# A four-layer graph network: how layers are joined, and where the third layer's node sums, residuals and gathers stand

## The edit

- Third layer (`kind` 2): a step's edge products, messages and node sums go in the order products of tiles 0 and 1, sums of half 0, products of tiles 2 and 3, transposes, sums of half 1. The residual of half 1 leaves DVE: PE adds the node rows with a product by the identity (128x512) and ACT copies the sum out of PSUM. Result statistics come at the end of a DVE step, the scales that follow from them one step later, and the store one step later as well.
- POOL copies the index of a gather ahead of the selections, and in the third layer the gathers stand behind the selections. The first indices are copied together.
- The block between the second and the third layer goes; its loads, weights (`next_weights`) and mixing coefficients (`next_mix`) are made in the second layer's prologue, in memory that this layer leaves free.
- The type coefficients are made by DVE: 5 of 16 rounds at the start of the plan phase, 11 in the first layer's prologue.
- In all four layers the first windows are loaded from inside the prologue, and the first node rows are normalised and transposed inside it. DVE no longer waits for a layer's weights at its start.

```diff
+PICK_AT = 23904
+W2_AT = R1 * D
+assert W2_AT + C_END <= R0 * P
+EARLY_ROUNDS = 5
...
+        coef_1 = gx_flat[:, 0:TILES * R1]
+        pick_s = ctx.enter_context(nc.semaphore("pick"))
+
+        def pick_rounds(dve, first, last):
+
+            acc = coef_1.rearrange("p (t b) -> p t b", b=R1)
+            for r in range(first, last):
+                dve.wait_ge(pick_s, 4 * r + 1)
+                for b in range(R1):
+                    dve.tensor_scalar(chosen[:, :, b], kind16, float(r), types[:, r * R1 + b:r * R1 + b + 1],
+                                      ALU.is_equal, ALU.mult).then_inc(pick_s, 1)
+                dve.wait_ge(pick_s, 4 * r + 3)
+                for b in range(R1):
+                    dve.tensor_tensor(acc[:, :, b], acc[:, :, b], chosen[:, :, b], ALU.add).then_inc(pick_s, 1)
...
+                sp.dma_start(kind16, type16).then_inc(types_ld, 16)
+                sp.dma_start(types, base_w.broadcast_to([P, N_TYPE16 * R1])).then_inc(types_ld, 16)
...
+                dve.memset(coef_1, 0.0).then_inc(pick_s, 1)
+                dve.wait_ge(types_ld, 32)
+                pick_rounds(dve, 0, EARLY_ROUNDS)
...
                 def pool_program(pool):
+                    def copy_index(e):
+                        pool.tensor_copy(src_at[:, e.phase, :], src_of[:, bass.ds(e.value * J, J)]
+                                         ).then_inc(s["index"], 1)
+
+                    def next_index(e):
+                        if e.at_least(BUFS):
+
+                            wait_apart(pool, s["eh"], e.value * J - (BUFS - 1) * J)
+                            copy_index(e)
+
                     def gather(e):
                         a = e.phase
-                        if e.at_least(BUFS):
-
-                            wait_apart(pool, s["eh"], e.value * J - (BUFS - 1) * J)
-                        pool.tensor_copy(src_at[:, a, :], src_of[:, bass.ds(e.value * J, J)]).then_inc(s["index"], 1)
                         wait_apart(pool, s["index"], e.value - gathered + 1)
                         for k in range(J):
                             pool.indirect_dma_start(gx_[:, e.phase, k, :], None, x_in,
                                                     bass.IndirectOffsetOnAxis(src_at[:, a, k:k + 1], 0)
...
-                    def pick_type(r):
-                        acc = coef[:, 0:TILES * R1].rearrange("p (t b) -> p t b", b=R1)
-                        if r == 0:
-                            pool.wait_ge(s["types"], 32)
-                        pool.wait_ge(s["pick"], 4 * r + 1)
-                        for b in range(R1):
-                            pool.tensor_scalar(picked[:, :, b], kind16, float(r),
-                                               types[:, r * R1 + b:r * R1 + b + 1], ALU.is_equal,
-                                               ALU.mult).then_inc(s["pick"], 1)
-                        pool.wait_ge(s["pick"], 4 * r + 3)
-                        for b in range(R1):
-                            pool.tensor_tensor(acc[:, :, b], acc[:, :, b], picked[:, :, b],
-                                               ALU.add).then_inc(s["pick"], 1)
-
...
+                    for e in range(gathered, BUFS):
+                        copy_index(number(e))
                     for e in range(gathered, GATHERED):
+                        next_index(number(e))
                         gather(number(e))
...
                         if has(i, GATHERED):
+                            next_index(i.plus(GATHERED))
+                        if kind == 2 and has(i, 1):
+                            selections(pool, sel_made, s["ndone"], i.plus(1), 0, copied, fresh)
+                        if has(i, GATHERED):
                             gather(i.plus(GATHERED))
-                        if 0 in sel_on_pool and has(i, 1):
+                        if kind == 0 and has(i, 1):
                             selections(pool, sel_made, s["ndone"], i.plus(1), 0, copied, fresh)
                         if has(i, 1):
                             keep_rows(i.plus(1))
                         if 1 in sel_on_pool and has(i, 1):
                             selections(pool, sel_made, s["ndone"], i.plus(1), 1, copied, fresh)
-                        if kind == 0 and isinstance(i.value, int) and i.value < FIRST_STEPS:
-                            pick_type(i.value)
-                        if kind == 0 and isinstance(i.value, int) and FIRST_STEPS <= i.value < LAST:
-                            pick_type(i.value - (LAST - N_TYPE16))
                         if kind == 1 and i.at_least(1):
...
+                    def load_next_weights():
+
+                        sp.dma_start(prod[:, 1, 0:R2 * 4], sph.rearrange("p m c -> p (m c)")).then_inc(s["next_ld"], 16)
+                        sp.dma_start(cols_s, sph_cols).then_inc(s["next_ld"], 16)
+                        sp.dma_start(coef[:], attr).then_inc(s["next_ld"], 16)
+                        sp.wait_ge(s["next_zero"], 1)
+                        for k, w in enumerate((w0, w1)):
+                            sp.dma_start(spread[0:32, k, :], w.rearrange("u a w -> u (a w)")
+                                         ).then_inc(s["next_ld"], 16)
+                        for k, w in enumerate((w2, w3, w4)):
+                            for i in range(3):
+                                sp.dma_start(spread[32 + i:P:3, 2 + k, :],
+                                             w.rearrange("u a w -> u (a w)")).then_inc(s["next_ld"], 16)
+
                     for i in range(NODES_AHEAD):
                         load_nodes(number(i))
-                    if kind == 0:
-                        sp.dma_start(kind16, type16).then_inc(s["types"], 16)
-                        sp.dma_start(types, base_w.broadcast_to([P, N_TYPE16 * R1])).then_inc(s["types"], 16)
+                    if kind == 1:
+                        load_next_weights()
                     for e in range(LEAD):
                         load_kinds(number(e + 2))
                         store_messages(sp, s["msg"], ms, number(e), row_w)
-                    for i in range(AHEAD):
-                        load_rows(sp, s["ndone"], ms, wl, number(i), row_w)
+                        if 2 <= e < 2 + AHEAD:
+                            load_rows(sp, s["ndone"], ms, wl, number(e - 2), row_w)
...
+                        if kind != 1 and i.at_least(stored):
+                            store(i.plus(-stored))
                         if has(i, LEAD):
                             store_messages(sp, s["msg"], ms, i.plus(LEAD), row_w)
...
+                    def bring_result(i, c):
+                        if i.at_least(BUFS):
+
+                            act.wait_ge(st[i.phase], i.lap * 16)
+                        act.wait_ge(s["ndone"], i.value * 2 + (c + 1))
+                        act.activation(res[:, i.phase, c * J:(c + 1) * J, 0:D],
+                                       psum[:, 5 + c, :].rearrange("p (j d) -> p j d", j=J),
+                                       ACT.Copy).then_inc(s["res1"], 1)
...
+                        if kind == 0 and 1 <= e.value <= 2:
+                            root_half(act, "n", NT, e.plus(-1))
                         edge_messages(e)
                         edge_evacuate(e.plus(1))
+                        if dense and e.value == 1:
+                            node_relu(number(0))
+                        if dense and e.value == 2:
+                            node_evacuate(number(0), 0)
+                            node_evacuate(number(0), 1)
                         if kind == 2:
...
-                        for i in range(2):
-                            root_half(act, "n", NT, number(i))
-                    if dense:
-                        node_relu(number(0))
-                        node_evacuate(number(0), 0)
-                        node_evacuate(number(0), 1)
                     def body(i):
                         if kind == 2:
                             if has(i, LEAD):
-                                edge_messages(i.plus(LEAD))
+                                edge_messages(i.plus(LEAD), (0, 1))
+                            if has(i, LEAD):
+                                edge_messages(i.plus(LEAD), (2, 3))
                             if has(i, LEAD + 1):
                                 edge_evacuate(i.plus(LEAD + 1))
+                            if has(i, LEAD + 2):
+                                edge_relu(i.plus(LEAD + 2))
+                            bring_result(i, 1)
                             if i.at_least(1):
                                 root_half(act, "o", NT, i.plus(-1))
-                            if has(i, LEAD + 2):
...
+                    def next_weights():
+                        dve.wait_ge(s["next_ld"], 16 * 14)
+                        dve.tensor_scalar(w_2[:, 0:32], spread[:, 0, :], sph_s[:, 0, 0:1], None,
+                                          ALU.mult).then_inc(s["next_w"], 1)
...
+                    def next_mix(i):
+
```

(114 more changed lines are left out.)

105 lines of the change are left out of this document (41 added, 64 removed).

## The program it belongs to

```
h = relu(layernorm(x)); x = x + L0(h)   # 8 relation matrices by edge_type_8, mean per (dst, type); + h @ root + bias
h = relu(layernorm(x)); x = x + L1(h)   # h @ self_weight + sum over edges of h[src] @ (sum_b base_w[type16, b] * bases[b])
h = relu(layernorm(x)); x = x + L2(h)   # edge tensor product of h[src] (32 scalars, 32 vectors) with edge_attr_9, w0..w4
h = relu(layernorm(x)); x = x + L3(h)   # gated messages, a GRU update, batch norm over the nodes
```

## The kernel as it stood

| | |
|---|---|
| time, median of 3 runs | 2636.75 us (2632.92 to 2638.53) |
| time of the profiled execution | 2634.66 us |
| its span in the profile | 2633.1 us |
| TensorE (PE) busy | 2121.7 us (81%) |
| VectorE (DVE) busy | 2019.7 us (77%) |
| ScalarE (ACT) busy | 1730.9 us (66%) |
| GpSimd (POOL) busy | 1516.2 us (58%) |

### One profiled run, no edit

The page is one execution under the profiler, slowest core; times in us unless marked ns, Lnnn a source line. Parts: engine busy times, 40 slices in busy tenths (PEclk is TensorE's granted clock), DMA queues, the critical chain, the costliest instruction groups (busy, mean ns, idle before and its releaser), DMA issues. The chain is left out here.

```text
span 2633.1 us, 57751 instructions
## 1 busy us (share of the span) xinstructions
PE 2121.7 (81%) x13342; PEld 1711.0 (65%) x13342; DVE 2019.7 (77%) x4935; ACT 1730.9 (66%) x4659; POOL 1516.2 (58%) x1992
## 2 busy tenths in 40 slices
PE   3799999999859999836767663699999999999354
PEld 2798999999749999835666663355555555555343
DVE  5597999999827777748999994488887888887432
ACT  1354666665549999837666661688888888886332
POOL 4488766766766666237777764765555555520222
PEclk9899999999969999968888896799999999999655
DMA  3465666666549999836887775455555545543898
GB/s 83 94 182 153 192 187 189 187 180 178 162 136 284 295 288 291 263 104 193 249 246 236 240 234 182 132 156 148 155 158 151 148 145 158 158 134 105 333 409 324
DMA packets 494086, 516.53 MB, mean 196 GB/s; under 512 B 55864, under 2 KB 410688, under 8 KB 493952
## 3 DMA queue, kind: packets, MB, share of 16 engines
q1 hardware_dynamic: 448480, 398.16, 48.2%
q0 software_dynamic: 45472, 116.88, 15.3%
HBM read 335.68 MB, written 179.14 MB: 196 GB/s over the span
## 5 line engine op out<-in xcount | busy, mean ns | idle before, releaser
L904 POOL DMA_INDIRECT wide<-x_w,src_at x392 | 378.2, 965 | 172.1 <-issue 83.9
L833 PE MATMUL psum<-wide,sel 128*128 128x128 f32 x2352 | 428.9, 292 | 23.0 <-POOL sel L803 10.1
L833 PEld LDWEIGHTS psum<-wide,sel 128*128 128x128 f32 x2352 | 358.4, 208 | 29.1 <-issue 15.4
L832 PE MATMUL psum<-w_all,nhT 128*128 128x128 f32 x1568 | 314.0, 283 | 52.8 <-DMA wide<-rows_later 18.9
L832 PEld LDWEIGHTS psum<-w_all,nhT 128*128 128x128 f32 x1568 | 243.1, 196 | 64.0 <-issue 38.9
L1478 POOL DMA_INDIRECT wide<-x_w,src_at x196 | 204.7, 1045 | 84.9 <-issue 45.9
L803 POOL TENSOR_SCALAR sel<-ids,rel_now 128x128 f32<-128x128 f32 x392 | 233.2, 607 | 20.3 <-POOL rel_now L797 10.3
L1244 DVE TENSOR_TENSOR wide<-psum,wide 128x512 f32<-128x512 f32 x294 | 201.0, 684 | 47.7 <-PE psum L833 47.4
L1478 POOL DMA_INDIRECT wide<-x_w,dst_at x196 | 199.8, 1019 | 64.5 <-issue 63.5
L904 POOL DMA_INDIRECT wide<-in_x,src_at x180 | 174.9, 972 | 79.9 <-issue 41.9
L874 DVE BATCH_NORM_STATS2 o_st<-wide 128x6 f32<-128x256 f32 x588 | 205.7, 413 | 0.5 <-DVE wide L1244 0.3
(11 more groups left out here) (183 smaller groups left out, 5685.3 us busy)
## 6 DMA issues: line engine op xcount, KB each, us to landing
wide<-x_w SPq DMA_DIRECT2D x192, 520.0 KB, 20.5
wide<-rows_later SPq DMA_DIRECT2D x1176, 64.0 KB
x_w<-wide SPq DMA_DIRECT2D x98, 520.0 KB
rows_later<-wide SPq DMA_DIRECT2D x147, 256.0 KB
x_w<-wide POOLq DMA_DIRECT2D x49, 520.0 KB
wide<-rows_first SPq DMA_DIRECT2D x392, 64.5 KB
wide<-in_x SPq DMA_DIRECT2D x49, 512.0 KB
out_x<-wide POOLq DMA_DIRECT2D x49, 512.0 KB, 7.4
```

The source lines that it names most:

```text
L832: pe.matmul(o, nhT[:, c, j * P:(j + 1) * P], node_w, start=True, stop=False)
L833: mm = pe.matmul(o, sel[:, c, j, :], win[:, i.phase, c * J + j, 0:D], start=node_w is None, stop=True)
L904: pool.indirect_dma_start(gx_[:, e.phase, k, :], None, x_in, bass.IndirectOffsetOnAxis(src_at[:, a, k:k + 1], 0)).then_inc(ga[a], 16)
```

## On the chip

The edit saved 3.5% of the run time.

The change took the kernel from 2635.61 to 2543.68 us (medians of 4 runs each on one chip, 2543.01 to 2544.41 after): ratio 0.9651, 95% interval 0.9634 to 0.9668, 91.9 us less. The profiled execution's span fell from 2633.1 to 2539.3 us.

The account below looks back on a forecast made before the run. The prediction took VectorE to bound the third layer's steps. It summed 25 (third layer) + 20 (block) + 15 - 4 (type coefficients) + 20 (joints) = 76 us saved, so about 2560 us, range 2530 to 2594.

Parts of the forecast that it names:

- Third layer: Third layer's steps: one 0.684 us residual add leaves full VectorE, about 28 us over 44 steps, counted as 25 for added waiting.
- The strongest rival: Third layer: ScalarE's next messages behind half 1's sums and late statistics, lockstep, step 1.7 us longer, about 2662 us; slower: 0.03.
- Joints: Ends of the four prologues: windows requested late; loading them earlier gives 8 us at the first, 4 at each other, 20.
- Type coefficients: First layer: relieving POOL of these rounds gains 15 us; VectorE takes about 20 us of them, costing perhaps 4.
- The preparation block: Between second and third layers: 10 us of block and barrier vanish, arithmetic moves into mostly idle VectorE time; net about 20 us.

## Looking back

### Why the prediction was right, and which terms of its sum were not

**The direction, the time and the range were right.** I forecast 2560 us with 2530 to 2594; it is 2543.68 us, ratio 0.9651 (0.9634 to 0.9668). The main cause is not one edit. With the first windows and node rows loaded and prepared late again the kernel took 38.4 us more; with the separate preparation block back 16.5 us more; with the type coefficients back on GpSimd 15.4 us more; and the third layer's steps took 24.2 us less than before in the profiled execution. Those make 94.5 us against 91.9 measured, but the agreement is partly luck, as the parts overlap: in the first layer's first 8 steps, which became 15.2 us shorter in all, undoing the early windows and rows cost 9.3 us and undoing the type coefficients 11.8.

**Third layer: 25 us forecast, 24.2 measured (27.4 to 28.3 by three other runs with the same steps), but by a reasoning that held only a part of the cause.** I said that VectorE, 47.81 us busy of 50, bounds the step, that taking a 0.684 us add off it is the gain (28 us over 44 steps, where 44 times 0.684 is 30), and that the new order merely "adds a little waiting". VectorE was full, and putting the add back alone cost 21.4 us (0.55 us a step). But with the add moved and the old order kept on TensorE, ScalarE and VectorE the kernel took 2592.02 us, 48.3 us more, a step of 9.36 us against 8.83 before the change: ScalarE's copy of the sum, which its next messages follow, then started 1.9 us after the sums, against 0.6 in the changed kernel. The woven order is what makes the move pay. And with only GpSimd's gathers put ahead of its selections again the kernel took 2573.66 us, a step of 8.83 us: all the gain in the step gone. GpSimd had been a second bound, hidden in a busy share of 38.08 us of 50. Before the change its loop without waits for others was 8.63 us of the mean step of 8.83, VectorE's 8.66; 0.83 us of waiting for an index just copied and the gaps of 0.3 us between gathers do not count as busy. GpSimd's order alone, in turn, gave a step of 8.71 us, as VectorE was still full. Each edit removes one bound; the step falls to 8.13 us only when all are gone, and there VectorE (8.13) and GpSimd (8.04) are both full again.

**The strongest rival was the right mechanism in the wrong place.** I wrote that ScalarE's messages could come to stand behind the sums of half 1 and put the engines in lockstep. That happens, with the old order (VectorE waits 13.6 us for ScalarE and 13.2 us for TensorE in 250 us); the woven order with late statistics, which I held to be its cause, is its cure.

**Joints (the ends of the four prologues): 20 us forecast, 38.4 measured; the term that was mis-sized.** I read one 10 us window at the end of the first prologue, in which TensorE was busy 4.68 us at half clock, and made it 8 us here and 4 us at each of the others. The window before it was nearly as empty: 30 and 19 products in the two, where 90 fit in each, so 131 are missing, 14 us at 9.2 per us:

```profile
100.00:110.00 10.00, 4.38 (x30) 3.34 (x28) 4.58 (x17) 4.16 (x14) 0.00 (x0) 0.85 0.29 71
```

With the windows and node rows late again 9.3 us are lost ahead of the first layer's steps and 9.3 more within its first 8. The gaps ahead of the second and fourth layer cost 8.2 and 8.5 us each, twice my 4; the one ahead of the third costs nothing, since it waits for GpSimd's selections behind nine groups of gathers. My reason, windows requested late, is not what the trace of the kernel before shows at the first joint. Its windows landed at 111.08 us, but the normalised node rows were done only at 110.94, and GpSimd's work on these (from 111.13), which by the code waits for the node rows alone, and its selections behind it held TensorE's first sums up to 116.79. Early windows alone would have given GpSimd nothing there, and early node rows alone 2.2 us at most by these times; the change made both early, and my reason had only the windows. How much of the 38.4 us belongs to each stays open.

In the kernel before all 16 first window loads started at 105.14 us, 1.6 us behind the store of the fifth group's messages at 103.55, though the first two groups' messages had been stored at 68.61 and 77.34: the loads stood on SyncE's queue behind waits that they did not need. The Trainium skill says where such a wait is spent, in "DMA: Bandwidth & Descriptors", section "Anatomy of one DMA — SWDGE (gpsimd) path": "any semaphore wait happens on the issuing sequencer before dispatch". This trace agrees for the queue of SyncE: moved ahead of the last two of those stores in the program, the first eight loads started at 85.15 us, 1.5 us behind the third store.

**Type coefficients: 15 less 4 us forecast, 15.4 net measured.** The net was near by luck, as both of its terms were too small. The rounds were worth 25.0 us on GpSimd, not 15, and cost 9.0 us on VectorE, not 4. I read the missing products (359 in a window against 426) rightly and took too few windows. The VectorE rounds, 19.2 us in all, fall partly in a prologue where it has 2 to 3 us free in 10, so they are not hidden.

**The preparation block: 20 us plus a quarter of the joints forecast, 16.5 measured.** The block and its barrier vanish, and the same work in the second layer's prologue moves that layer's first add by less than 2 us. The joint ahead of the third layer gave nothing beyond this.

What stays open: the woven order with gathers first and the add on VectorE was not tried, the early windows and the early node rows were not undone apart, and the second layer's steps took 340.2 us here against 342.2 to 347.0 in eight runs with the same code for them, which I can't attribute.

### What to carry to other kernels

When several engines are busy for most of a step, add up each engine's loop from one instance of an instruction to the next, gaps included and waits for others left out, and not its busy share: the engine at 76% busy was bound by 8.63 us of an 8.83 us step. Moving work off the fullest engine pays only if the receiving engine's new instruction does not hold up what others wait for, so change its place in the order together with the move; undo the edits one at a time before crediting any of them, and do not expect the parts to add up. At a joint, look for requests that sit in a queue behind a wait they don't need, follow what else becomes ready at the same moment, and count the products missing over all the empty windows, not in one.

### What the runs showed of the hardware

- An indirect DMA right behind the copy of its own index waited 0.82 us for it; with 2.35 us of other work between the two, the gap before it was 0.16 us.
- Window loads of 64 KB left SyncE's queue at 0.58 us each (16 in 9.33 us).
- The 16 rounds of type coefficients kept VectorE busy for 19.2 us, and GpSimd for 53.4 us when they stood there.
- The identity product of 128x512 in f32 is recorded as two instructions of 725 ns on average, 62.4 us over the layer, more than twice the 29.7 us of the ScalarE copy behind it. I had forecast a time like the copy's; TensorE was 39.81 us busy of 50 with it, and VectorE shows no wait for TensorE in that kernel from 1200 to 1450 us.
